# Graph attention layer: the own group scored and packed in parts of 2, 2 and 4 tiles

**Profiler page.** The page is one execution under the profiler, slowest core; times in us unless marked ns, Lnnn a source line. Parts: engine busy times, 40 slices in busy tenths (PEclk is TensorE's granted clock), DMA queues, the critical chain, the costliest instruction groups (busy, mean ns, idle before and its releaser), DMA issues.

```text
span 201.2 us, 4669 instructions; the slowest of 8 cores (199.8 to 201.2 us)
## 1 busy us (share of the span) xinstructions
PE 193.8 (96%) x1704; PEld 170.4 (85%) x1704; DVE 165.1 (82%) x479; ACT 156.4 (78%) x364; POOL 27.5 (14%) x26
## 2 busy tenths in 40 slices
PE   8978989999999999999999999999999999999991
PEld 8978778888888888888888888888888888888871
DVE  0598999999999999999999999997996666014564
ACT  2769998899999999999999999799969000026653
POOL 1070597003000300300030003000300000000000
PEclk9999999999999999999999999999999999999999
DMA  4999999999999999978998899845500000000112
GB/s 94 255 296 428 311 331 357 322 348 345 334 340 337 319 291 287 318 243 300 280 298 303 259 339 275 264 192 208 212 0 3 2 0 3 0 0 29 52 52 78
DMA packets 7797, 43.80 MB, mean 218 GB/s; under 512 B 864, under 2 KB 1888, under 8 KB 2912
## 3 DMA queue, kind: packets, MB, share of 16 engines
q1 hardware_dynamic: 7632, 43.26, 65.2%
q10 hardware_dynamic: 144, 0.26, 0.5%
HBM read 42.47 MB, written 1.05 MB: 216 GB/s over the span
## 4 chain that ended last, share of the span: by engine, by line
PE 83%; DMA 6%; DVE 5%; ACT 2%; issue 1%; SPq 1%; DVEq 0%
PE acc L1030 27%; PE acc L1027 27%; PE acc L1028 27%; DMA arena<-adj_columns 6%; DVE arena L753 1%; PE acc L1055 1%; SPq L373 1%; DVE out_rows_sb L879 1%; DVE arena L741 1%; PE acc L1064 1%; PE acc L1071 1%; PE acc L1067 1%; ACT arena L452 1%; DVE stats L651 0%; ACT r_bc L513 0%
## 5 line engine op out<-in xcount | busy, mean ns | idle before, releaser
L1027 PE MATMUL acc<-arena 128*128 128x257 f16 x512 | 138.8, 272 | 1.1 <-DVE arena L753 1.1
L1030 PE MATMUL acc<-arena 128*128 128x257 f16 x512 | 139.5, 275 | 0.0
L1028 PE MATMUL acc<-arena 128*128 128x257 f16 x512 | 139.0, 272 | 0.0
L753 DVE SCALAR_TENSOR_TENSOR arena<-r_bc,u_word,arena 128x1024 f32<-128x1024 f32 (+1 forms) x65 | 82.4, 1268 | 8.1 <-PE acc L1030 7.9
L452 ACT ACTIVATE arena<-arena 128x1024 bf16<-128x1024 int32 x64 | 66.5, 1044 | 1.4 <-DMA arena<-adj_columns 1.4
L1027 PEld LDWEIGHTS acc<-arena 128*128 128x128 f16 x512 | 50.4, 99 | 8.5 <-DVE arena L753 2.3
L1028 PEld LDWEIGHTS acc<-arena 128*128 128x128 f16 x512 | 49.6, 97 | 7.5
L1030 PEld LDWEIGHTS acc<-arena 128*128 128x128 f16 x512 | 49.7, 97 | 6.5
L503 ACT ACTIVATE arena<-arena,value_scale 128x256 f16<-128x256 f32 x64 | 30.3, 495 | 0.0
L741 DVE SCALAR_TENSOR_TENSOR arena<-arena,value_scale 128x256 f16<-128x256 f32 x64 | 29.8, 476 | 0.0
L440 POOL TENSOR_TENSOR rstd<-var_eps,neg_half 128x8 f32<-128x8 f32 x8 | 14.4, 1806 | 107.0 <-DVE var_eps L682 107.0
(11 more groups left out here) (73 smaller groups left out, 102.0 us busy)
## 6 DMA issues: line engine op xcount, KB each, us to landing
arena<-adj_columns SPq DMA_DIRECT2D x32, 1024.0 KB, 8.7
arena<-x_nodes SPq DMA_DIRECT2D x6, 1024.0 KB, 10.5
x_own<-x_own_pairs SPq DMA_DIRECT2D x4, 256.0 KB, 6.1
arena<-x_nodes SPq DMA_DIRECT2D x2, 512.0 KB, 11.2
out_rows<-out_rows_sb SPq DMA_DIRECT2D x8, 128.0 KB, 1.7
score_sb<-w_columns_attn ACTq DMA_DIRECT2D x1, 258.0 KB, 5.5
w_sb<-w_rows SPq DMA_DIRECT2D x1, 256.0 KB, 9.6
```

The lines of the kernel that those rows point to most:

```text
L753: nc.vector.scalar_tensor_tensor(out=word[:, j % WORD_RING, rows], in0=r_bc[:, rows], scalar=u_word[:, j:j + 1], in1=mask[:, j % MASK_RING ...
L1027: nc.tensor.matmul(sums, high, value_high, start=(j == 0), stop=False)
L1028: last = nc.tensor.matmul(sums, rest, value_high, start=False, stop=False)
L1030: last = nc.tensor.matmul(sums, high, value_rest, start=False, stop=(j == TILES - 1))
```

**Starting point.**

| | before |
|---|---|
| time, median of 3 | 203.76 us |
| profiled execution: its time | 203.04 us |
| profiled execution: its span, slowest core | 201.2 us |
| spans of the 8 cores | 199.8 to 201.2 us |
| TensorE busy | 193.8 us (96%) |
| VectorE busy | 165.1 us (82%) |
| ScalarE busy | 156.4 us (78%) |
| GpSimd busy | 27.5 us (14%) |
| TensorE in the chain that ended last | 83% |
| waits of TensorE for words (line 753) | 1.1 us in 2 waits |
| granted TensorE clock, mean by core | 0.988 to 1.000 |

**Reference program.**

```python
h = jnp.maximum(_layernorm(x, axis=-1), 0.0)        # x: 8192 x 256
# _L0_gnn_ref(adj, h, W, attn):
h = features @ W                                     # W: 256 x 256
s1 = h @ a1                                          # a1, a2: halves of attn
s2 = h @ a2
e = jax.nn.leaky_relu(s1[:, None] + s2[None, :], negative_slope=ALPHA)
e = jnp.where(adjacency > 0, e, NEG_BIG)             # adjacency: 8192 x 8192
attention = jax.nn.softmax(e, axis=1)
h_prime = attention @ h
return jax.nn.elu(h_prime)                           # the layer returns x + this
```

**Modification.** The own group is scored and packed in three parts, of tiles 0 and 1, 2 and 3, and 4 to 7. The word of r is cut and written after one dot instead of among the first three. Dots of tiles 4 and 5 stand behind word 1, those of 6 and 7 behind word 2. The second part is packed behind word 1, the third behind word 3. In the second group ScalarE measures 6 tiles instead of 5; the norm steps stand at tile 6 instead of 4; its scores are finished behind word 7 instead of ahead of it. GpSimd begins centring the second group when the word of r is written. The numbers of TensorE's filler products are 26 and 5 instead of 22 and 6.

```diff
-BY_ACT = (2, 5) + (4,) * (GROUPS - 2)
+BY_ACT = (2, 6) + (4,) * (GROUPS - 2)
-WARM_FIRST, WARM_SECOND, WARM_THIRD = 15, 22, 6
+WARM_FIRST, WARM_SECOND, WARM_THIRD = 15, 26, 5
...
-        PARTS = ((0, GROUP // 2), (GROUP // 2, GROUP)) + tuple((n * GROUP, (n + 1) * GROUP) for n in range(1, GROUPS))
+        PARTS = ((0, 2), (2, 4), (4, GROUP)) + tuple((n * GROUP, (n + 1) * GROUP) for n in range(1, GROUPS))
...
-        HIGHS_FIRST = ((3,), (4,), (5,), (6,), (7,), (), (), ())
-        ACT_SQUARES_FIRST = ((), (0, 1, 2), (3, 4), (), (), (), (), ())
+        HIGHS_FIRST = ((), (4,), (5,), (6,), (7,), (), (), ())
+        ACT_SQUARES_FIRST = ((), (0, 1), (2, 3), (4, 5), (), (), (), ())
-        MEASURED_IN = (((), (5,), (6, 7), (), (), (), (), ()),) \
+        MEASURED_IN = (((), (), (), (), (6, 7), (), (), ()),) \
-        OWN_DOTTED_BEFORE, OWN_DOTTED_AT = (4, 5), (6, 7)
-        SCORED_AT, PACK_AT, MEANS_FIRST_AT = 1, 2, 2
+        OWN_DOTTED_BEFORE, OWN_DOTTED_AT = (2, 3), ((), (4, 5), (6, 7)) + ((),) * (GROUP - 3)
+        SCORED_AT, OWN_SCORED_AT, PACK_AT, MEANS_FIRST_AT, NORM_FIRST_AT = 1, 2, 3, 4, 6
-        DOTTED_IN = (((), (), (), (0, 1), (2, 3), (4,), (5,), (6, 7)),) \
+        DOTTED_IN = (((), (), (), (0,), (1, 2), (3, 4), (5, 6, 7), ()),) \
...
                 if n == 1:
+                    pool.wait_ge(r_word_ready, 2)
...
             value_high(0, 1)
+            exps(1)
             make_mask(1)
+            make_mask(2)
+            mean_by_act(1, 2)
             value_high(0, 2)
-            make_mask(2)
+            value_high(0, 3)
             make_mask(3)
-            for i in range(2, BY_ACT[1]):
-                mean_by_act(1, i)
+            mean_by_act(1, 3)
+            exps(2)
+            mean_by_act(1, 4)
+            mean_by_act(1, 5)
...
             dot_s2(0, 0)
-            dot_s2(0, 1)
             dve.wait_ge(r_exp_ready, 1)
             cut(r_high[:, :], r_own[:, :]).then_inc(r_high_ready, 1)
-            dot_s2(0, 2)
...
-            dot_s2(0, 3)
+            for k in range(1, PARTS[0][1]):
+                dot_s2(0, k)
             finish_s2(0)
             for i in OWN_DOTTED_BEFORE:
                 dot_s2(0, i)
+            finish_s2(1)
             pack(0)
...
-                    if more and k == GROUP - 1:
+                    if more and k == GROUP - 1 and g > 0:
 
                         last_scores(n)
...
+                    if g == 0 and k == GROUP - 1:
+                        last_scores(1)
...
-                    if more and k == GROUP // 2:
+                    if more and k == (GROUP // 2 if g > 0 else NORM_FIRST_AT):
                         norm_step(n, 0)
                         norm_step(n, 1)
                     if g == 0:
                         if k == SCORED_AT:
-                            for i in OWN_DOTTED_AT:
-                                dot_s2(0, i)
-                            finish_s2(1)
+                            pack(1)
+                        for i in OWN_DOTTED_AT[k]:
+                            dot_s2(0, i)
+                        if k == OWN_SCORED_AT:
+                            finish_s2(2)
                         if k == PACK_AT:
-                            pack(1)
+                            pack(2)
```

More of the change, by code:

```diff
@@ L322, in last_part @@
         def last_part(n):
-            return n + 1
+            return n + 2
         def chain_before(n):
-            return n * NORM_STEPS + (n + 1 if n else 0) * PACK_STEPS
+            return n * NORM_STEPS + (n + 2 if n else 0) * PACK_STEPS
         def chain_normed(p):
-            return p * PACK_STEPS + max(p, 1) * NORM_STEPS
+            return p * PACK_STEPS + max(p - 1, 1) * NORM_STEPS
         FIRST_STEPS = (GROUP - BY_ACT[0]) // 2
@@ L549, in _ @@
                     if g == 0:
-                        if k == 0:
-                            exps(1)
                         for i in HIGHS_FIRST[k]:
@@ L705, in finish_s2 @@
                 dve.wait_ge(s2_dotted, PARTS[p][1])
-                dve.wait_ge(rstd_ready, max(p, 1))
+                dve.wait_ge(rstd_ready, max(p - 1, 1))
                 nc.vector.tensor_tensor(s2_all[:, tiles_of(p)], raw_s2[:, tiles_of(p)], rstd[:, tiles_of(p)],
```

**After the run.** Change in run time: +0.71%.

The changed kernel is slower: 205.82 us (205.05 to 206.00, median of 5 runs) beside 203.87 us before (203.68 to 204.94, 5 runs). The ratio is 1.0071, 95% interval 1.0047 to 1.0094, so 1.0 to 1.9 us are lost; the medians alone differ by 1.95 us.

What follows compares the result with a forecast made beforehand. TensorE was taken to bound the kernel from its first product to the end of the aggregation. With the start unchanged and a loss at value 8, 203.8 plus 0.7 made 204.5 us, range 203.3 to 205.2 us.

Steps and rivals of the forecast that it cites:

- The start stays: Before the first product: mask 0 and VectorE's word 0 wait for the first adjacency columns, so the start does not move.
- Word 5 level within 0.2 us: VectorE up to word 5: two more dots and a third packing (0.45 us) offset by work shed, level within 0.2 us.
- From word 5 to word 8, 7.6 us against 6.5 us: VectorE's stretch behind word 5: norm steps, one dot and standing through the second group's exponentials make 7.6 us against 6.5.
- TensorE loses 0.5 to 1.1 us: At the rest of value 8, done at 40.9 to 41.5 us, wanted at 40.4 us; nothing gives the loss back.
- The way to the other side: Gaps before words 2 and 3 go, GpSimd disturbs VectorE less, value 8 in time: 203.2 us; chance of faster 0.20.

**Why the prediction was wrong.**

The measured time, 205.82 us, is slower than before as forecast (204.5 us was predicted), but it lies above the range of 203.3 to 205.2 us; the loss forecast was 0.7 us, the loss by the ratio is 1.45 us, by the medians 1.95 us, and by the time from the first product to the end of the last, called the aggregation below, 1.6 us.

**Main cause.** It is the own group's third part, with what had to move for it. With the own group in two parts again and everything else of the change kept, the kernel took 203.98 us beside 204.32 us for the kernel before, ratio 0.9982 (0.9961 to 1.0002), and the aggregation fell from 178.0 to 176.1 us (176.4 us before the change). The new order of the second group's work is not the cause: with three parts and the old order the kernel took 207.24 us, ratio 1.0132 (1.0102 to 1.0163), aggregation 179.3 us. In the changed kernel the third part puts two more dots (0.69 us), one more packing (0.65 us) and ScalarE's exponentials ahead of mask 1 into the stretch in which VectorE makes the first words just in time for TensorE, and it makes value 4 wait for a packing behind word 3 (a hole of 0.52 us). TensorE stands for it before words 1, 4 and 5, and briefly before word 2. Of the 1.9 us between three parts and two, 0.5 us is the place of two of the dots, shown below; how the rest divides among packing, mask 1 and value 4 is read from rows and was not tested piece by piece.

**The start stays.** The prediction had the first word wait for the first adjacency columns, so that nothing done to the start would show. This held on the slowest core: the first product comes 2.82 us behind mask 0 and mask 0 when its load lands, against 2.83 us before the change. It did not hold on every core: on three cores, whose mask 0 waited for no load, the first product came 3.64 to 3.65 us behind it, against 3.92 to 3.93 us on three such cores before, 0.3 us sooner. The kernel before with only the changed start (r's word behind one dot, GpSimd behind r, fillers 26 and 5) took 203.98 us, ratio 1.0008 (0.9983 to 1.0032).

**Word 5 level within 0.2 us.** This is the step that failed. The prediction set two dots and a packing of 0.45 us against what VectorE sheds, and called the sum level, with TensorE wanting the word at that very time. Measured, word 5 comes 1.1 us later, counted from the first product (15.4 against 14.4 us as medians; on the slowest cores 16.3 against 15.2 us of VectorE's time from word 0 on). What the sum left out are VectorE's holes: it now stands for mask 1 (0.17 us) and for value 4 (0.52 us), 0.25 and 0.61 us by the starts of the instructions. That is 0.86 us of the 1.12 us that the stretch grew by on the slowest cores. The work alone brings the other 0.26 us, little more than the prediction allowed: the packing took 0.65 us, not 0.45 us, as its last instruction took 0.38 us instead of 0.17 us, but the words of this stretch lost 0.3 us less beside GpSimd than before. The prediction named both waits, in words, but did not add them; its gap before words 4 and 5, said to be the size of the one that goes (0.60 us), came out as 0.44 + 0.78 = 1.22 us. Half of the lateness can be had back by one move: with the dots of tiles 4 and 5 back ahead of the first packing, where VectorE stands 1.0 us idle, the aggregation fell by 0.54 us (the time was 204.81 us, ratio 1.0039).

**From word 5 to word 8, 7.6 us against 6.5 us.** The prediction had VectorE's work from the end of word 5 to the end of word 8 grow by this much, from the norm steps, a dot and the wait for the second group's exponentials. This held: 7.7 us (from 34.70 to 42.41 us) against 6.4 to 6.5 us. With the scores of the second group ahead of word 7 again the wait for value 8 (0.38 us) went and the aggregation fell by 0.4 us (the time was 204.93 us, ratio 1.0054).

**TensorE loses 0.5 to 1.1 us.** It lost 1.6 us. The prediction put the rest of value 8 at 40.9 to 41.5 us, wanted at 40.4 us. It was done at 43.1 us, which is 42.0 us when the first product, 1.14 us later on this core, is put where it was before. This estimate stood on the word 5 that was put too early, and the late word 5 goes into it in full.

**The way to the other side** needed the gaps before words 2 and 3 to go, VectorE to be disturbed less by GpSimd, and value 8 to come in time. Only the gap before word 3 went; the short one before word 2 grew from 0.13 to 0.26 us. GpSimd disturbed VectorE as much as before: from word 0 to word 5 the starts of VectorE's instructions beside GpSimd's centring show about 0.9 us lost in all both before and after, before in two words and three shorter instructions, after in shorter ones alone. Value 8 came late. And with ScalarE's means of tiles 4 and 5 taken ahead of the third part's exponentials (205.41 us), word 3 took 1.50 us beside GpSimd's centring where the other words took 1.28 us. The Trainium skill says in "SBUF — State Buffer", section "Who interferes with whom", that a VectorE instruction with two inputs in SBUF contends with a GpSimd instruction that reads SBUF, and calls the shared port pair "an exclusive lock". That the two disturb each other agrees with these rows. That one would keep the other out for a whole instruction does not show in them: the loss seen in a word, 0.22 us, is much shorter than one centring of GpSimd (1.13 to 1.84 us), and before the change GpSimd centred without a break from 22.17 to 32.05 us while VectorE's words, dots and rests of values ran on; here the rows decide.

**What to carry to other kernels.**

Where one engine makes items just in time for another, a finer first part is paid for in that stretch: count every instruction of the added round (here six short ones, 0.65 us) and the way through the other engine and back, and add the holes into the same sum rather than naming them beside it. Before work is moved from ahead of the first item into the loop, look whether the engine there is idle anyway: here the start of the slowest core hung on a load, and two dots that were free became half a microsecond. Look at every core for this: in that same kernel, on a core whose load was there in time, the same two dots ahead of the first packing put the first product 4.35 us behind mask 0 instead of 3.65 us. Compare kernels by a stretch that starts with the event whose place varies (here the first product): over the cores of the changed kernel that stretch lay within 0.45 us, the first product within 1.8 us. Look first whether the event itself was late for another reason: before the change one core, granted half of TensorE's clock while it ran its filler products, began only at 19.16 us, and its 175.2 us, 1.2 us less than on the others, are no gain.

**What the runs showed that I had not expected.**

Removing one wait of an engine can leave its neighbour's hole nearly whole: with two means (0.80 us) out of ScalarE's way, VectorE's hole went from 0.52 to 0.34 us only, since ScalarE then waited 0.73 us for VectorE's own packing, and the aggregation stayed at 178.0 us.

Mask 0 begins at very different times in one kernel: in the profiled execution before the change between 12.35 and 15.24 us on the eight cores, after it between 13.78 and 16.39 us. Not all of this is the landing of the first adjacency columns: on four cores before and three after, ScalarE went on to mask 0 without a wait. Where it waited for the load, mask 0 began between 14.45 and 15.24 us before, between 15.04 and 16.39 us after, and between 14.53 and 16.00 us with only the changed start put into the kernel before, whose time was unchanged. So the later landing is not put down to the change here; what sets it was not tested.
